# A decoder layer on one core: five opening query groups exchanged by ScalarE, and the handover between batch items reordered

### What is the reference?

```python
def reference(x, ctx_512, wq, wk, wv, wo, Wq, Wkv_expand, Wout, w_gate, w_up, w_down):
    x = x + self_attention(layernorm(x))      # 32 heads, 8 KV heads of 64, rotary embedding,
                                              # causal window of 32 keys back, softmax, @ wo.T
    x = x + cross_attention(layernorm(x), ctx_512)   # 16 heads of 16, keys and values expanded
                                              # from a latent of 64, causal, softmax, @ Wout.T
    h = silu(layernorm(x) @ w_gate) * (layernorm(x) @ w_up)    # 1024 wide
    h = keep_2_largest_of_each_4(h)           # by magnitude
    return x + h @ w_down
```

### What was edited?

Five groups, q2 to q6, are exchanged by ScalarE before item 0, each into a place of its own in `prob` or `pT`. VectorE releases the PSUM bank after its first product, and GpSimd waits for the second on a new semaphore. In the first three window units of an item, the second unit's maximum and the first unit's sum now stand ahead of the cross keys' lower half (`keys_rest`). The addition of the down output moves from the end of an item into the next one, and so do the magnitudes of the second chunk, except for the last item.

```diff
-SWAPPED = {2: 2, 4: 3, 6: 2}
+SWAPPED = (2, 3, 4, 5, 6)
...
+        swaps = dict(zip(SWAPPED, (prob[:, 1], prob[:, 2], prob[:, 3], pT[:, 0], pT[:, 1])))
...
     # VectorE, rope_swapped
-                dve.wait_ge(s_swap, list(SWAPPED).index(g) + 1)
-                dve.tensor_tensor(t[:, 0], half_banks(name, b), trig_sb[:, 0:1, :].broadcast_to([P, 2, S]), ALU.mult)
-                other = prob[:, SWAPPED[g], :].rearrange("p (c s) -> p c s", c=2)
-                dve.tensor_tensor(t[:, 1], other, trig_sb[:, 1:2, :].broadcast_to([P, 2, S]), ALU.mult)                   .then_inc(drained(name, b), 1)
+                dve.wait_ge(s_swap, SWAPPED.index(g) + 1)
+                dve.tensor_tensor(t[:, 0], half_banks(name, b), trig_sb[:, 0:1, :].broadcast_to([P, 2, S]), ALU.mult)\
+                   .then_inc(drained(name, b), 1)
+                other = swaps[g].rearrange("p (c s) -> p c s", c=2)
+                dve.tensor_tensor(t[:, 1], other, trig_sb[:, 1:2, :].broadcast_to([P, 2, S]), ALU.mult)\
+                   .then_inc(s_swapped, 1)
...
+            def first_units(b, prior):
+                unit_max(b, 0)
+                for i in range(1, HEAD):
+                    unit_max(b, i)
+                    unit_sum(b, i - 1)
+                    if i == 1:
+                        keys_rest(prior)
...
     # VectorE, batch: after the window units
                     for t in range(TT):
                         row_moments(rows[b + 1], 0, 3 * b + 2, t)
+                    if b:
+                        add_out("down", b - 1, b - 1)
                     for t in range(TT):
                         normalise(rows[b + 1], 0, 3 * b + 2, t, ("ln3", b - 1) if b else ("ln1", None))
+                elif b:
+                    add_out("down", b - 1, b - 1)
                 if b:
                     sparsify(b - 1, 1)
...
     # VectorE, batch: the end
                 if more:
-                    unit_max(b + 1, 0)
-                    keys_rest(b)
-                    for i in range(1, HEAD):
-                        unit_max(b + 1, i)
-                        unit_sum(b + 1, i - 1)
+                    first_units(b + 1, b)
                 else:
                     sparsify(b, 1)
-                add_out("down", b, b)
+                    add_out("down", b, b)
...
     # GpSimd, rope_sums
+                if b is None and name[0] == "q" and g in SWAPPED:
+                    pool.wait_ge(s_swapped, SWAPPED.index(g) + 1)
+                else:
+                    wait_drained(pool, name, b)
...
     # ScalarE, batch: the window units i = 3 to 11
                     if i < NQB:
                         unit_exp(b, i)
+                    elif b and i < NQB + 2:
+                        magnitudes(b - 1, 1, i - NQB)
...
     # ScalarE, batch: the feed-forward
-                    for j in range(2):
-                        magnitudes(b, c, j)
+                    if c == 0 or not more:
+                        for j in range(2):
+                            magnitudes(b, c, j)
...
     # ScalarE, opening
-                if g == QG // 2:
+                if g == QG // 2 - 1:
                     v_copy("v0", None, 0)
...
+            unit_exp(0, 0)
             latent_keys(None)
-            for i in range(HEAD):
+            for i in range(1, HEAD):
                 unit_exp(0, i)
```

More of the change, by code:

```diff
@@ L208, in build @@
         s_swap = sem("s_swap")
+        s_swapped = sem("s_swapped")
         s_wk = sem("s_wk")
@@ L1035, in _ @@
                     dve.tensor_copy(mask_sb[:], mask_f).then_inc(s_cbf, 1)
[L1036 to L1040, removed]
+            first_units(0, None)
             for b in range(B):
@@ L1053, in rope_sums @@
             def rope_sums(name, b, n):
-                wait_drained(pool, name, b)
                 g = int(name[1:])
+                if b is None and name[0] == "q" and g in SWAPPED:
+                    pool.wait_ge(s_swapped, SWAPPED.index(g) + 1)
+                else:
+                    wait_drained(pool, name, b)
                 t = rope[:, (n - 1) % 2]
@@ L1147, in swap_halves @@
                 wait_filled(act, name, b)
-                earlier = [h for h in SWAPPED if h < g and SWAPPED[h] == SWAPPED[g]]
-                if earlier:
-                    wait_drained(act, f"q{earlier[-1]}", b)
                 for at in (0, 64):
-                    to = prob[at:at + 64, SWAPPED[g], :].rearrange("p (c s) -> p c s", c=2)
+                    to = swaps[g][at:at + 64, :].rearrange("p (c s) -> p c s", c=2)
                     ins = act.activation(to, half_banks(name, b)[64 - at:P - at], ACT.Copy, scale=-1.0)
```

### Where does the old version spend its time?

How to read it: one execution, slowest core, us unless ns; L and a number is a source line. 1 busy time by engine, 2 the same in 40 slices (tenths; PEclk the granted TensorE clock), 3 DMA queues, 4 the chain that set the end, 5 groups by cost and what they waited for, 6 DMA issues and landing times.

```text
span 423.0 us, 8030 instructions
## 1 busy us (share of the span) xinstructions
PE 398.2 (94%) x2981; PEld 320.0 (76%) x2982; DVE 286.3 (68%) x610; ACT 206.1 (49%) x531; POOL 160.3 (38%) x160
## 2 busy tenths in 40 slices
PE   8998999899998899999999899999999898988996
PEld 8667778667697777777798777877789676756795
DVE  5977931779768971688858992678857992346263
ACT  1373731587335731487444642287444452188330
POOL 4552790388311420377510430167620340057000
PEclk9998999999999999999999999999999999999999
DMA  7975431312001200242001300242000400230000
GB/s 218 355 288 146 123 104 37 114 26 70 3 7 67 84 2 25 77 124 71 0 8 51 102 0 2 99 108 62 2 2 2 149 2 2 82 95 0 2 2 25
DMA packets 33447, 28.90 MB, mean 68 GB/s; under 512 B 18689, under 2 KB 28033, under 8 KB 33153
## 3 DMA queue, kind: packets, MB, share of 16 engines
q1 hardware_dynamic: 33408, 28.40, 21.4%
HBM read 19.21 MB, written 5.24 MB: 58 GB/s over the span
## 4 chain that ended last, share of the span: by engine, by line
PE 60%; DVE 18%; ACT 8%; issue 7%; POOL 4%; DMA 1%; SPq 1%; POOLq 0%; DVEq 0%; ACTq 0%
PE ps L569 13%; PE ps L442 11%; PE ps L633 7%; PE ps L512 7%; ACT prob L1178 4%; PE ps L533 3%; PE ps L451 3%; PE ps L555 3%; PE ps L649 3%; POOL prob L1071 2%; DVE mx L869 2%; DVE total L883 2%; DVE rope L841 2%; PE ps L608 2%; PE ps L494 2%
## 5 line engine op out<-in xcount | busy, mean ns | idle before, releaser
L1071 POOL TENSOR_TENSOR prob<-prob,inv 128x512 f32<-128x512 f32 x80 | 83.4, 1048 | 97.9 <-DVE inv L889 97.8
L442 PE MATMUL ps<-xnT,wqk_sb 128*128 128x256 f32 x320 | 77.9, 384 | 0.8 <-DVE rope L841 0.4
L442 PEld LDWEIGHTS ps<-xnT,wqk_sb 128*128 128x128 f32 x320 | 57.5, 190 | 12.2 <-issue 5.7
L1178 ACT ACTIVATE prob<-ps,mx 128x128 f32<-128x128 f32 (+1 forms) x128 | 53.1, 435 | 15.5 <-DVE mx L867 12.3
L1064 POOL TENSOR_TENSOR qs<-rope 128x512 f32<-128x512 f32 x32 | 40.8, 1274 | 43.4 <-DVE rope L841 40.7
L512 PE MATMUL ps<-ident_sb,prob 128*128 128x128 f32 x320 | 49.3, 278 | 7.5 <-POOL prob L1071 7.5
L1188 ACT ACTIVATE pT<-ps 128x512 f32<-128x512 f32 x80 | 48.0, 604 | 12.0 <-PE ps L512 11.7
L841 DVE TENSOR_TENSOR rope<-ps,trig_sb 64x512 f32<-64x512 f32 x74 | 50.9, 688 | 1.0
L512 PEld LDWEIGHTS ps<-ident_sb,prob 128*128 128x128 f32 x320 | 36.6, 140 | 16.4 <-POOL prob L1071 11.9
L867 DVE TENSOR_REDUCE mx<-ps 128x2 f32<-128x512 f32 (+1 forms) x48 | 32.7, 689 | 13.0 <-PE ps L494 12.4
L1050 POOL TENSOR_TENSOR rstd<-vareps,power 128x1 f32<-128x1 f32 x24 | 13.1, 550 | 73.8 <-DVE vareps L820 73.6
(11 more groups left out here) (123 smaller groups left out, 687.0 us busy)
## 6 DMA issues: line engine op xcount, KB each, us to landing
k<-kx SPq DMA_DIRECT2D x32, 128.0 KB, 2.9
q<-qx SPq DMA_DIRECT2D x32, 128.0 KB, 2.5
vb<-v_sb SPq DMA_DIRECT2D x42, 64.0 KB, 2.1
wqk_sb<-in_wqk SPq DMA_DIRECT2D x4, 512.0 KB, 7.5
work<-in_wgu SPq DMA_DIRECT2D x4, 512.0 KB, 8.8
wo_sb<-in_wo SPq DMA_DIRECT2D x1, 2048.0 KB, 14.5
vb<-v_sb SPq DMA_DIRECT2D x36, 32.0 KB, 2.2
wd_sb<-in_wd SPq DMA_DIRECT2D x1, 1024.0 KB, 5.8
```

Source lines behind the costliest of these rows:

```text
L442: mm = pe.matmul(o[:, half, :], wqk_sb[:, k, g, half, :], xnT[:, 0, k, :], start=(k == 0), stop=(k == KT - 1))
L1071: pool.tensor_tensor(p, p, inv[:, i % ND, 0:g].unsqueeze(2).broadcast_to([P, g, 512 // g]), ALU.mult).then_inc(s_norm, 1)
L1178: ins = act.activation(prob[:, i % ND, h * k:(h + 1) * k], ps[:, BANK_S + i % 2, h * k:(h + 1) * k], ACT.Exp, bias=mx[:, i % ND, h:h + 1], ...
```

### How long did it take before?

| | before |
|---|---|
| time, median of 3 runs | 424.14 us (423.71 to 425.94) |
| profiled execution: own time, span | 424.8 us, 423.0 us |
| PE busy | 398.2 us (94%) |
| DVE busy | 286.3 us (68%) |
| ACT busy | 206.1 us (49%) |
| POOL busy | 160.3 us (38%) |
| chain that ended last | PE 60%, DVE 18%, ACT 8%, issue 7%, POOL 4% |

### Did it help?

Change in run time: -1.1%.

The changed kernel takes 419.24 us (median of 4 runs, 419.11 to 420.09) against 423.96 us before; the ratio is 0.9887, with a 95% interval of 0.9865 to 0.9908. The forecast was 420.3 us.

A forecast was written before the change was run, and what follows sets the result against it. VectorE was taken to bound the three handovers, with nothing counted for the opening. 424.14 - 5.7 (handovers) + 1.9 (TensorE's wait in the last item) = 420.3 us, range 417.8 to 422.3.

The forecast's parts named there:

- the gain at the handovers: At the three handovers between batch items: 3 x 1.9 = 5.7 us won in all.
- the price in the last item: Last item: moved magnitudes queue behind ScalarE's window outputs, sparsifying and normalisation end late, TensorE's transposes wait about 1.9 us.
- VectorE bounds the handover, and its idle time can be filled: Handovers: VectorE's 1.80 us idle ahead of the lower key half is filled; fourth unit's maximum starts 2.1 us sooner.
- TensorE follows by 1.9 us: Handovers: TensorE, with about 1.8 us of gaps in the same stretch, follows VectorE by about 1.9 us each.
- The moved magnitudes let the first exponential through 0.6 us sooner: Handovers, ScalarE: with the second magnitudes moved away, the first exponential can start about 0.6 us sooner.
- The addition of the down output leaves VectorE's path: Handovers: the 0.64 us spent on the down output go to where VectorE waits for GpSimd's inverse root.
- The middle items pay nothing: Middle items: more window output work lies in between, so the moved magnitudes just fit.
- Nothing for the opening: Opening: banks free about 0.7 us sooner, but TensorE runs query projections without a gap; nothing counted.

### Why was the prediction right about the time, and where its steps were wrong?

The main cause of the gain is the order on VectorE at the three handovers between batch items. Before, the lower half of the cross keys stood ahead of the second window unit's maximum and waited 1.80 us for ScalarE, which was still busy with magnitudes, a table load of 1.28 us and the first exponential. The change puts independent work into this wait. A handover is measured here from the start of item 0's first output projection on TensorE to the start of item 1's: 96.31 us before, 93.86 after. The kernel before with nothing but this order took 419.50 us against 424.53 (ratio 0.9892, 0.9857 to 0.9928), as much as the whole change (0.9887), and its handover took 94.51 us: 1.80 less, all of the wait. With the order alone undone, the changed kernel took 423.59 us instead of 419.24.

**The time.** 420.3 us were forecast, with a range of 417.8 to 422.3, and 419.24 were measured. That it came so close is in part luck: the gain at the handovers (5.7 us forecast, 7.33 in the traces) and the price in the last item (1.9 forecast, 3.12) were both too small, and the two errors covered each other.

**VectorE bounds the handover, and its idle time can be filled.** Right. The forecast was 2.1 us sooner for the fourth unit's maximum; it was 2.42 us.

**TensorE follows by 1.9 us.** Mis-sized: each handover gave 2.45 us, three of them 7.33 instead of 5.7. The forecast went by the gaps that the timeline before marks on TensorE: 0.54, 0.67, 0.35 and 0.24 us, 1.80 in all. Matmul ends are modelled and overlap the next start, so marked gaps are too short: the groups ahead of these gaps are marked 1.89 and 1.05 us long, but where nothing waits (in the changed kernel) the next group starts 1.73 and 0.89 us after theirs. Four times 0.16 us more gives 2.44. VectorE's own shift of 2.42 us was the better measure.

**The moved magnitudes let the first exponential through 0.6 us sooner.** Wrong as a gain. With the new order the first sum starts when the second unit's subtraction ends, and with the magnitudes in their old place the exponential ends less than 0.1 us behind the moment at which the sum could start. With the magnitudes put back in the changed kernel, the handover took 93.91 us, against 93.86. They matter only with the old order, where the 0.6 us do show: putting the lower key half first again cost 1.24 us per handover with the magnitudes moved, against the 1.80 us that the order won with them in place.

**The addition of the down output leaves VectorE's path.** Right: with it put back at the end of the item, the handover took 0.58 us more by the trace, and the kernel 421.43 us instead of 419.24. So a handover's 2.45 us are 1.80 for the order, 0.58 for the addition, and next to nothing for the magnitudes.

**The price in the last item: 1.9 us, at TensorE's transposes.** The forecast had the moved magnitudes delay the 2-of-4 choice, this the normalisation, and this TensorE's transposes. The mechanism was right up to VectorE: the second magnitudes queue on ScalarE behind the window outputs, and the 2-of-4 choice starts only when they end (342.62, after 6.55 us of idle time). The place and the size were wrong. TensorE stopped one step earlier, at the second tile's output projection, since that takes the PSUM bank which the late addition has to drain; it waited 2.44 us there, 1.64 more than the 0.80 us it waited before at this place. Then the granted clock fell to 0.50, and the way from this projection to the first cross queries took 5.46 us; with ten matmuls on constants put into the wait the clock stayed at 1.00 and it took 3.67 us, so the low clock cost 1.79. The stretch from the last item's first projection to the end grew by 3.12 us against the kernel before, and by 3.47 against the changed kernel with the magnitudes put back, which took 417.36 us, faster than the change as it is. The step that failed is the one that looked for the wait where the data was needed and not where the bank was.

**The middle items pay nothing.** Right for TensorE: from item 1's first output projection to its first cross queries it took 16.65 us before (147.56 to 164.21) and after (143.82 to 160.47). VectorE does wait there, 2.54 us ahead of the choice in items 1 and 2 of the changed kernel. But TensorE has a value projection of the next item to run first and comes back to the bank at 156.63, when the addition that drains it (155.42, 0.42 us long) is done.

**Nothing for the opening.** Right as a time, wrong in its reason. I said that TensorE runs the query projections without a gap; three groups of them in the chain took 5.84 us and now take 5.20, and the first scores start 0.46 us sooner. The kernel before with nothing but the five exchanged groups took 423.89 us against 424.09, ratio 0.9996 (0.9982 to 1.001): a gain of this size is too small to show in the times.

### What carries over to other kernels?

An engine that works in order and waits for another's result wants the independent pieces of its list ahead of that wait; check this first, since here one moved call gave as much as the whole change. Before work is moved to a later place in another engine's queue, list who waits for it there, by data and by buffer: here a bank that was to be reused stopped TensorE one step sooner than the value itself. And try each part alone: here one of the three moved pieces cost more than it gave, and the sum hid it.

### What did the runs show of the hardware that was not expected?

The granted clock fell after a short pause. In the last item of the changed kernel TensorE was busy for 0.99 us from 344 to 346 and then stood idle for 2.44 us up to 348.23. The clock still read 1.00 up to 348.5, then 0.77 to 349 and 0.50 from there to 352, and 0.96 from 352 to 354. With matmuls on constants in the pause it stayed at 1.00, and the eight matmuls behind it took 1.89 us instead of 3.29. Readings of 0.50 and 1.00 are its two levels, 1.2 and 2.4 GHz. The Trainium skill, TensorE: Matmul & The Clock Gate, section "What's actually happening", says that the throttled level is the default, that activity releases it, and gives the same two levels for the idle and the busy state. The rows at 0.50 and 1.00 agree; 0.77 and 0.96 stand in windows in which the level changed.

A fall also comes and goes in the opening. There TensorE has only marked gaps of 0.36 to 0.57 us ahead of the first window scores, in all kernels alike, yet the profile before reads 0.50 from 33 to 36 us, that of the kernel with the exchange alone 1.00, and that of the changed kernel with the magnitudes back 0.55. Executions of one and the same kernel differ too: nine of 26 of the kernel before show a mean clock of 0.995 or 0.996, the others 0.999 or 1.000. At the low clock the first unit's scores take 1.72 us instead of 0.90 in the chain, 0.82 us that a single profile would have put down to the change. Why one execution falls and the next doesn't stays open.

The Trainium skill, ScalarE: Activation LUTs, section "What ACT_TABLE_LOAD costs", gives 1283 ns for the load itself; the trace agrees with 1.28 us (the load at 129.29 in the kernel before).
